# Maxima rows copied into the query tiles by ScalarE's DMA queue instead of SyncE's, in an attention and mixture-of-experts kernel

## The chip, the cores and the metric

One core of a Trainium2 chip runs the whole program. The core has five engines with instruction streams of their own: TensorE (PE, matmuls; PEld is its weight load), VectorE (DVE), ScalarE (ACT), GpSimd (POOL) and SyncE (SP), which here only issues transfers. DMA transfers are issued by an engine and carried out by 16 DMA engines. The metric is the device time in microseconds (us), the median of several runs; less is better. A profile is one execution recorded by the hardware, with a span of its own.

## What is computed

Two layers over x of shape (8, 512, 256) in float32: cross attention with 16 heads of width 16, then a feed-forward layer with 8 experts of which each token uses two.

```python
q = _split_heads(q_in @ Wq.T); k = _split_heads(mem @ Wk.T); v = _split_heads(mem @ Wv.T)
scores = jnp.einsum('bhqd,bhkd->bhqk', q, k) / jnp.sqrt(jnp.float32(D_HEAD))
scores = jnp.where(mem_mask, scores, -jnp.inf)
attn = jax.nn.softmax(scores, axis=-1)
out = jnp.einsum('bhqk,bhkd->bhqd', attn, v)          # then @ Wo.T
...
x = x + xattn(layernorm(x), ctx_1024, mask, Wq, Wk, Wv, Wo)
x = x + ffn(layernorm(x), Wg, W1, b1, W2, b2)   # top-2 of 8 experts, gelu, capacity per expert
```

## The kernel before

The attention runs batch by batch (8 batches of 512 tokens), the experts after it. A batch has 16 steps (STEPS), numbered 0 to 15: four groups of four heads (g = step // 4), and in each group four tiles of 128 keys. A step j computes, for the four heads of the group, the transposed scores of one key tile (`scores_t`, L570, into psT), then ScalarE's exponentials of them (`exp_step`, L782, into probs), and, one step behind, the product with V (`values`, L581, into psO).

The softmax needs each query's maximum before the exponential. It is computed from scores of its own, 49 rows deep and not transposed (`scores_max`, L557, into psMax), which run LEAD = 3 pairs of heads (six steps) ahead: in steps 0 to 9 they belong to the same batch, from step 10 on to the next one. They therefore need, from step 10 on, the next batch's Q and K in Qs and Ks. At the first of them TensorE waits for all staging copies:

```python
if qt == 0 and par == 1:
    if pair == 0:
        for i in range(2):
            pe.wait_ge(staged_q[i], QPARTS * (b + 1))
            pe.wait_ge(staged_k[i], KPARTS * (b + 1))
```

DVE reduces these scores to negated maxima (L910, negmax). A job named R0 to R3 (one for each group) lets TensorE transpose them (L614) and DVE split them into a high and a low part, mhi (L930) and mlo (L932), 16 x 128 each. `put_max` then copies them with four small transfers of 4 KB into two rows of the query tile Qs for each parity of head, so that the matmul L570 subtracts the maximum by itself. Each transfer increments the semaphore mrow[g]; L570 waits for it at the first step of group g.

Jobs are matmul work placed between the steps by a fixed table, JOBS: R1 stands in step 2, R2 in step 6, R3 in step 10, R0n (group 0 of the next batch) behind step 13. Others are the projections of the next batch (Q0n, K0n, K1n, Q1n in steps 3, 4, 5, 6; V), the output projection of the batch before (O0p, O1p in steps 7 and 8) and its gates (Lp, Pp in steps 12 and 15). The gates' arithmetic is spread over DVE's slots from step 12 on, and Pp (L638) waits for its result. All jobs share one bank, psM, and are numbered; the semaphore job_rd says how many were read out, and `number(...)` gives a job's number.

SyncE issues nearly all transfers of the attention, in one written order on one queue (q1). In a batch: od for group 3 of the batch before, xA, den and oT, cT, **the maxima of group 1**, xR (L455), rdend (L378, after DVE's reciprocal L1028), rb (L381, after rdend has landed), a weight chunk out and the next one in (L405, L399), the staging of Q half 0 (L342) and K half 0 (L348), od for group 0, K half 1, **the maxima of group 2**, weight chunks, Q half 1, od, **the maxima of group 3**, weight chunks, od, **the maxima of group 0 of the next batch**, weight chunks. Before each put_max it waits for its R job in job_rd. A staging copy moves 256 KB from 16 rows each.

ScalarE's stream in a step is four exponentials, and between them read-outs of jobs and the copies `split` (L819) of half a weight chunk from raw to whi, which wait for the chunk to land: chunk 0 in step 2, chunk 1 in step 6, chunk 2 in step 10, chunk 3 in step 13. ScalarE issues transfers of its own only once, behind the attention (L886, the expert biases, queue q10). The first batch (FIRST) has no work for a batch before it, and the last (LAST) none for a next one; LAST loads expert weights into Ws instead of staging.

Of the kernel before, what the change touches and what calls it, by code (L numbers as in the profile page):

```python
# [63 lines left out]
ONE, SROWS, TROWS = 3 * DH, 3 * DH + 1, 3 * DH + 3  # L64
# [36 lines left out]
def build(nc, x, ctxT, mask, WqT, WkT, WvT, WoT, Wg, W1, b1, W2, b2, out):  # L101
    with ExitStack() as ctx:
# [235 lines left out]
        def _(sp):  # L338
# [18 lines left out]

            def put_max(g, q):

                for par in range(2):  # L360
                    for a, part in enumerate((mhi, mlo)):
                        r = 64 * par + SROWS + a
                        sp.dma_start(Qs[r:r + 1, q, 2 * g:2 * g + 2, :],  # L363
                                     part[8 * par:8 * par + 8, g % 2, :]).then_inc(mrow[g], 16)

            def out_load(n):
# [66 lines left out]
            stage_q(1, 0)  # L433
            sp.wait_ge(job_rd, 8)
            put_max(0, 0)

            def body(b, kind, q):
# [10 lines left out]
                if kind != LAST:  # L448
                    sp.wait_ge(job_rd, num("V1") + 1)
                    sp.dma_start(cT[:, :, :], ctxT[b + 1].rearrange("(k p) n -> p k n", p=P)).then_inc(ct_in, 16)  # L450
                sp.wait_ge(job_rd, num("R1") + 1)
                put_max(1, q)
                if kind != FIRST:
# [27 lines left out]
                if kind != LAST:  # L481
                    sp.wait_ge(job_rd, num("K1n") + 1)
                    sp.sem_inc(sp_step, 1)
                    stage_k(b + 1, 1, 1 - q)
                sp.wait_ge(job_rd, num("R2") + 1)
                put_max(2, q)
                store_chunk(b, 0)
# [8 lines left out]
                store_out(1)  # L496
                sp.wait_ge(job_rd, num("R3") + 1)
                put_max(3, q)
                store_chunk(b, 1)
# [5 lines left out]
                store_out(2)  # L505
                if kind != LAST:
                    sp.wait_ge(job_rd, num("R0n") + 1)
                    put_max(0, 1 - q)
                store_chunk(b, 2)
# [265 lines left out]
        @block.scalar  # L775
        def _(act):
            def exp_step(b, j, hh):
                n = STEPS * b + j
# [48 lines left out]
            for n, name in enumerate(AHEAD[:-1]):  # L827
                job(-1, FIRST, name, n)

            def body(b, kind, q):  # L830
                names = jobs_of(kind)
                for j in range(STEPS):
                    amid, after = ([n for n in half if n in names] for half in JOBS[j])
                    for hh in range(G):
                        exp_step(b, j, hh)
                        if hh == 1 and j % QT == 0:
                            if j > 0:
                                out_copy(b, j // QT - 1)
                            elif kind != FIRST:
                                out_copy(b - 1, NG - 1)  # L840
# [579 lines left out]
```

## Time and profile before

| | us |
|---|---|
| median of 3 runs | 1438.57 |
| lowest and highest | 1437.48, 1447.39 |
| the profiled execution's own time | 1442.0 |
| its span in the profile | 1440.4 |
| PE busy | 1120.3 (78% of the span) |
| DVE busy | 757.0 (53%) |
| ACT busy | 556.0 (39%) |
| POOL busy | 532.1 (37%) |
| mean granted TensorE clock | 0.83 |

The granted clock has two levels, 1.00 (2.4 GHz) and 0.50 (1.2 GHz); a mean between them says how the time was divided. The attention's steps run from 70 us to 845 us of the span, the experts' tiles from about 938 us to the end. The median and the profiled execution differ by 3.4 us, so that a time worked out from the profile has to be moved by that much. Shares of busy time are means over both parts.

### The profile page before, as it was taken

Reading aid. Unit: us, or ns where it says so; the run is one execution under the profiler, and the core shown is the slowest. Engines: PE = TensorE matmul, PEld = TensorE weight load, DVE = VectorE, ACT = ScalarE, POOL = GpSimd, SP = SyncE. Lnnn points to the kernel's source line nnn. Section 1 sums busy time; section 2 is a strip of 40 time slices with the busy share of each in tenths; the row PEclk is TensorE's granted clock in tenths of the full one; section 3 lists DMA queues with packets and bytes.
Section 4 is the critical chain, followed back from the end, with each engine's and each line's share of the span. In section 5 each row is a group of like instructions: output and inputs, shape, how many; then the busy total and the mean of one; then the engine's idle time right before and its main releaser. Section 6 shows DMA issues by size and latency. Waiting matters only on the chain.

```text
span 1440.4 us, 23317 instructions
## 1 busy us (share of the span) xinstructions
PE 1120.3 (78%) x6146; PEld 707.2 (49%) x6147; DVE 757.0 (53%) x1451; ACT 556.0 (39%) x1057; POOL 532.1 (37%) x580
## 2 busy tenths in 40 slices
PE   4396869768577688688588633199999999999997
PEld 1132324233233243233233312088888888888886
DVE  2465755547456466466365312355555555555654
ACT  1065634435344355345255320033333333333332
POOL 3121312414214223214124131635555555555553
PEclk9588985977877778768666755599999999999999
DMA  7556783873954945935936747213453525222230
GB/s 174 56 90 140 196 161 113 156 173 98 166 137 114 181 105 160 154 118 145 140 125 208 292 126 275 105 23 83 114 134 85 124 52 136 42 35 37 36 40 9
DMA packets 89135, 175.03 MB, mean 122 GB/s; under 512 B 16868, under 2 KB 44396, under 8 KB 86772
## 3 DMA queue, kind: packets, MB, share of 16 engines
q1 hardware_dynamic: 67236, 141.55, 41.7%
q0 software_dynamic: 20544, 27.57, 9.9%
q10 hardware_dynamic: 1296, 5.24, 1.0%
q8 instruction: 23, 0.38, 0.1%
q14 instruction: 36, 0.29, 0.1%
HBM read 88.11 MB, written 61.23 MB: 104 GB/s over the span
## 4 chain that ended last, share of the span: by engine, by line
PE 52%; DMA 19%; DVE 8%; SPq 8%; issue 5%; DVEq 3%; ACT 2%; POOL 1%; POOLq 0%; ACTq 0%
PE psMax L738 13%; DMA Qs<-mlo 12%; PE psT L715 10%; PE psO L581 7%; PE psT L570 7%; SPq L363 3%; PE psMax L726 3%; DMA out<-y,meta_in 2%; PE psMax L557 2%; DVE negmax L910 2%; SPq L348 2%; PE psM L607 2%; DMA rdend<-rden 2%; PE psM L633 2%; PE psM L601 2%
## 5 line engine op out<-in xcount | busy, mean ns | idle before, releaser
L910 DVE TENSOR_REDUCE negmax<-psMax 128x2 f32<-128x1024 f32 x256 | 309.7, 1219 | 252.2 <-PE psMax L557 248.9
L782 ACT ACTIVATE probs<-psT 128x512 f32<-128x512 f32 x512 | 281.5, 597 | 307.2 <-PE psT L570 301.8
L570 PE MATMUL psT<-Qs,Ks 51*128 51x512 f32 x512 | 245.3, 554 | 157.8 <-DMA Qs<-mlo 109.6
L570 PEld LDWEIGHTS psT<-Qs,Ks 51*128 51x128 f32 x512 | 100.8, 230 | 333.7 <-issue 138.2
L557 PE MATMUL psMax<-Ks,Qs 49*128 49x512 f32 x512 | 234.0, 562 | 25.1 <-DMA Qs<-Qhi 18.3
L715 PE MATMUL psT<-Ws,XT 128*128 x852 | 229.6, 405 | 2.5 <-DVE XT L1180 1.3
L738 PE MATMUL psMax<-Ws,hT 128*128 x1704 | 221.8, 285 | 7.5 <-DVE hT L1192 7.5
L738 PEld LDWEIGHTS psMax<-Ws,hT 128*128 128x128 f32 x1704 | 208.4, 188 | 10.7 <-issue 10.7
L581 PE MATMUL psO<-probs,V 128*32 128x512 f32 x1024 | 176.2, 768 | 1.2 <-ACT probs L782 1.2
L715 PEld LDWEIGHTS psT<-Ws,XT 128*128 128x128 f32 x852 | 151.5, 190 | 29.4 <-issue 3.1
L877 ACT CAST hT<-psMax 128x512 fp32r<-128x512 f32 x142 | 76.3, 589 | 229.6 <-PE psMax L726 229.6
L1267 POOL TENSOR_TENSOR wlo<-raw,whi 128x1024 fp32r<-128x1024 f32 x32 | 75.6, 2362 | 196.3 <-ACT whi L819 196.1
L1386 POOL DMA_INDIRECT out<-y,meta_in x71 | 114.4, 1612 | 78.1 <-DVE y L1208 58.0
L1172 DVE TENSOR_TENSOR hb<-psT,b1r 128x512 f32<-128x512 f32 x142 | 98.0, 690 | 53.9 <-PE psT L715 49.4
L557 PEld LDWEIGHTS psMax<-Ks,Qs 49*128 49x128 f32 x512 | 94.8, 232 | 31.7 <-issue 20.8
L1192 DVE TENSOR_TENSOR hT<-psMax,hT 128x512 fp32r<-128x512 f32 x142 | 91.4, 686 | 17.4 <-ACT hT L877 15.6
L1245 POOL TENSOR_TENSOR r<-mv,mhalf 128x4 f32<-128x4 f32 x17 | 17.7, 1040 | 221.8 <-DVE mv L904 221.7
L1205 DVE TENSOR_TENSOR y<-psMax,b2r 128x256 f32<-128x256 f32 x71 | 30.1, 425 | 126.9 <-PE psMax L738 126.9
L1358 POOL DMA_INDIRECT meta_in<-table,rowidx x73 | 71.2, 976 | 58.9 <-POOL rowidx L1355 51.7
L872 ACT ACTIVATE hg<-hb 128x512 f32<-128x512 f32 x142 | 83.4, 629 | 6.7 <-DVE hb L1172 6.2
L1365 POOL DMA_INDIRECT X<-h2d,meta_in x71 | 70.0, 986 | 21.6 <-issue 20.7
L726 PE MATMUL psMax<-ident,hg 128*128 128x128 f32 x568 | 74.1, 273 | 0.7
(151 smaller groups left out, 1087.4 us busy)
## 6 DMA issues: line engine op xcount, KB each, us to landing
raw<-W SPq DMA_DIRECT2D x32, 512.0 KB, 7.3
wparts<-whi SPq DMA_DIRECT2D x32, 512.0 KB, 4.6
wparts<-wlo SPq DMA_DIRECT2D x32, 512.0 KB, 6.5
Ws<-wparts SPq DMA_DIRECT2D x16, 1024.0 KB, 12.8
Ws<-wparts SPq DMA_DIRECT2D x32, 512.0 KB, 4.1
Qs<-Qhi SPq DMA_DIRECT2D x32, 256.0 KB, 15.9
Ks<-Khi SPq DMA_DIRECT2D x32, 256.0 KB
od<-oraw SPq DMA_DIRECT2D x32, 256.0 KB, 6.3
```

The costliest lines, as they stand in the source:

```text
L557: last = nc.tensor.matmul(psMax[:, 2 * (qt % 2) + par, :], Qs[rows, q, pair, qt * P:(qt + 1) * P].bitcast(F32R), Ks[rows, q, pair, :].bitc ...
L570: nc.tensor.matmul(psT[:, hh % 2, :], Ks[rows, q, 2 * g + hh // 2, kt * P:(kt + 1) * P].bitcast(F32R), Qs[rows, q, 2 * g + hh // 2, :].bit ...
L581: last = nc.tensor.matmul(psO[32 * hh:32 * hh + 32, :], V[:, kt, g * G + hh, :], probs[:, j % 2, hh, :], start=(kt == 0), stop=(kt == QT - 1))
L715: last = nc.tensor.matmul(psT[:, half, :], XT[:, a, k, :].bitcast(F32R), Ws[:, bass.ds(slot, 1), w, at_:at_ + 512].bitcast(F32R), start=(k ...
L726: last = nc.tensor.transpose(psMax[:, 2 + half, k * P:(k + 1) * P], hg[:, c * P:(c + 1) * P], ident[:, :])
L738: last = nc.tensor.matmul(psMax[:, u % 2, 0:D], hT[:, a, c, :].bitcast(F32R), Ws[:, bass.ds(slot, 1), w, at_:at_ + D].bitcast(F32R), start ...
L782: nc.scalar.activation(probs[:, j % 2, hh, :], psT[:, hh % 2, :], ACT.Exp, scale=SCALE).then_inc(exp_rd, 1)
L872: nc.scalar.activation(hg[:, half * 512:(half + 1) * 512], hb[:, half * 512:(half + 1) * 512], ACT.Gelu).then_inc(h_g, 1)
L910: v.tensor_reduce(both[:, :, 4 * (pair % 2) + qt], psMax[:, 2 * (qt % 2):2 * (qt % 2) + 2, :], AX, ALU.max, negate=True).then_inc(max_rd, 1)
L1172: v.tensor_tensor(hb[:, half * 512:(half + 1) * 512], psT[:, half, :], b1r[:, bass.ds(e, 1), half * 512:(half + 1) * 512], ALU.add).then_i ...
L1192: v.tensor_tensor(hT[:, 1, cols, :].bitcast(F32R), psMax[:, 2 + half, :].rearrange("p (k n) -> p k n", k=4), hT[:, 0, cols, :], ALU.subtra ...
L1386: g.indirect_dma_start(out_rows, bass.IndirectOffsetOnAxis(ap=meta_in[:, u, 2:3].bitcast(U32), axis=0), y[:, u % 2, :], None, compute_op=A ...
```

## The change

`put_max` moves from SyncE's function to ScalarE's, with `act.dma_start` in place of `sp.dma_start`: the same four transfers, the same semaphores, on ScalarE's queue. ScalarE issues them behind the last exponential of steps 2, 6 and 10 (groups 1, 2 and 3) and behind the second exponential of step 14 (group 0 of the next batch), after a wait for the R job. The first batch's group 0 is issued ahead of the loop. In SyncE's stream the transfers and their waits for R jobs are gone, the rest stands in its old order.

```diff
--- before.py
+++ after.py
@@ -355,14 +355,6 @@
                 sp.dma_start(od[g * G:g * G + G, :, :].rearrange("h r n -> (h r) n"),
                              oraw[:, g % 2, :]).then_inc(o_out[g % 2], 16)
 
-            def put_max(g, q):
-
-                for par in range(2):
-                    for a, part in enumerate((mhi, mlo)):
-                        r = 64 * par + SROWS + a
-                        sp.dma_start(Qs[r:r + 1, q, 2 * g:2 * g + 2, :],
-                                     part[8 * par:8 * par + 8, g % 2, :]).then_inc(mrow[g], 16)
-
             def out_load(n):
 
                 sp.wait_ge(o_out[0], 32 * n)
@@ -431,8 +423,6 @@
             stage_k(0, 1, 0)
             sp.wait_ge(job_rd, 6)
             stage_q(1, 0)
-            sp.wait_ge(job_rd, 8)
-            put_max(0, 0)
 
             def body(b, kind, q):
                 num = lambda name: number(b, kind, name)
@@ -448,8 +438,6 @@
                 if kind != LAST:
                     sp.wait_ge(job_rd, num("V1") + 1)
                     sp.dma_start(cT[:, :, :], ctxT[b + 1].rearrange("(k p) n -> p k n", p=P)).then_inc(ct_in, 16)
-                sp.wait_ge(job_rd, num("R1") + 1)
-                put_max(1, q)
                 if kind != FIRST:
                     wait(sp, x1_done, 2 * (b - 1))
                     sp.dma_start(xR[:, :, :], ROWS4(b - 1)).then_inc(xr_in, 16)
@@ -482,8 +470,6 @@
                     sp.wait_ge(job_rd, num("K1n") + 1)
                     sp.sem_inc(sp_step, 1)
                     stage_k(b + 1, 1, 1 - q)
-                sp.wait_ge(job_rd, num("R2") + 1)
-                put_max(2, q)
                 store_chunk(b, 0)
                 load_chunk(b, 2)
                 if kind == LAST:
@@ -494,8 +480,6 @@
                     stage_q(1, 1 - q)
                 sp.wait_ge(o_copy, 4 * b + 2)
                 store_out(1)
-                sp.wait_ge(job_rd, num("R3") + 1)
-                put_max(3, q)
                 store_chunk(b, 1)
                 load_chunk(b, 3)
                 if kind == LAST:
@@ -503,9 +487,6 @@
                     load_quarters((0, 1), (2,))
                 sp.wait_ge(o_copy, 4 * b + 3)
                 store_out(2)
-                if kind != LAST:
-                    sp.wait_ge(job_rd, num("R0n") + 1)
-                    put_max(0, 1 - q)
                 store_chunk(b, 2)
                 if kind != LAST:
                     load_chunk(b + 1, 0)
@@ -774,6 +755,14 @@
 
         @block.scalar
         def _(act):
+            def put_max(g, q):
+
+                for par in range(2):
+                    for a, part in enumerate((mhi, mlo)):
+                        r = 64 * par + SROWS + a
+                        act.dma_start(Qs[r:r + 1, q, 2 * g:2 * g + 2, :],
+                                     part[8 * par:8 * par + 8, g % 2, :]).then_inc(mrow[g], 16)
+
             def exp_step(b, j, hh):
                 n = STEPS * b + j
                 if hh == 0:
@@ -827,12 +816,21 @@
             for n, name in enumerate(AHEAD[:-1]):
                 job(-1, FIRST, name, n)
 
+            act.wait_ge(job_rd, 8)
+            put_max(0, 0)
+
             def body(b, kind, q):
                 names = jobs_of(kind)
                 for j in range(STEPS):
                     amid, after = ([n for n in half if n in names] for half in JOBS[j])
                     for hh in range(G):
                         exp_step(b, j, hh)
+                        if hh == 3 and j in (2, 6, 10):
+                            act.wait_ge(job_rd, number(b, kind, f"R{(j + 2) // 4}") + 1)
+                            put_max((j + 2) // 4, q)
+                        if (j, hh) == (14, 1) and kind != LAST:
+                            act.wait_ge(job_rd, number(b, kind, "R0n") + 1)
+                            put_max(0, 1 - q)
                         if hh == 1 and j % QT == 0:
                             if j > 0:
                                 out_copy(b, j // QT - 1)
```

SyncE, a middle batch, from cT to the rb loads, before:

```order
L450 DMA cT<-ctxT 128x2x512 [waits job_rd]
L363 DMA Qs<-mhi 1x8x128 [waits job_rd]
L363 DMA Qs<-mlo 1x8x128
L363 DMA Qs<-mhi 1x8x128
L363 DMA Qs<-mlo 1x8x128
L455 DMA xR<-x 128x4x256
L378 DMA rdend<-rden 128x64 [waits den_rd]
L381 DMA rb<-rdend 128x1x512 [waits den_st]
```

The same place in the changed kernel:

```order
L440 DMA cT<-ctxT 128x2x512 [waits job_rd]
L443 DMA xR<-x 128x4x256
L370 DMA rdend<-rden 128x64 [waits den_rd]
L373 DMA rb<-rdend 128x1x512 [waits den_st]
```

xR, rdend and rb now follow cT without the wait for the R job and without the four copies.

ScalarE, steps 13 to 15 of a middle batch, before:

```order
L853 ACTIVATE small<-small 128x32 [waits shifted]
L782 ACTIVATE probs<-psT 128x512 [waits st_mm]
L819 CAST whi<-raw 128x512 [waits w_raw1,w_st1]
L782 ACTIVATE probs<-psT 128x512 [waits st_mm] x2
L819 CAST whi<-raw 128x512
L782 ACTIVATE probs<-psT 128x512 [waits st_mm,pv_mm]
L782 ACTIVATE probs<-psT 128x512 [waits st_mm] x3
```

And in the changed kernel:

```order
L771 ACTIVATE probs<-psT 128x512 [waits st_mm] x2
L808 CAST whi<-raw 128x512
L771 ACTIVATE probs<-psT 128x512 [waits st_mm,pv_mm]
L771 ACTIVATE probs<-psT 128x512 [waits st_mm]
L763 DMA Qs<-mhi 1x8x128 [waits job_rd]
L763 DMA Qs<-mlo 1x8x128
L763 DMA Qs<-mhi 1x8x128
L763 DMA Qs<-mlo 1x8x128
```

The four copies, the first with a wait for a job that DVE reads out, stand between the second and the third exponential of step 14. In steps 2 and 10 they stand behind the fourth exponential, ahead of the second L808 copy of the chunk; in step 6 ahead of the read-out of Q1n.

## Rows read from the trace of the kernel before

**Rows 1.** The list of waits: engine, line, waited for: us in total, times, longest.

```profile
ACT whi L819 <- DMA raw<-W: 33.9, 8, 7.2
...
PE psT L570 <- DMA Qs<-mlo: 109.6, 21, 11.5
...
PEld psT L570 <- DMA Qs<-mlo: 53.7, 12, 11.9
...
PE psM L638 <- DVE small L1010: 12.1, 7, 5.1
```

**Rows 2.** Timeline, TensorE, first matmul of groups 1, 2, 3 (batch 3), 2 (batch 7).

```profile
362.56 0.49 PE L570 MATMUL psT<-Qs,Ks 51*128 51x512 f32 x1 [1.84 <-DMA Qs<-mlo]
...
399.41 0.78 PE L570 MATMUL psT<-Qs,Ks 51*128 51x512 f32 x1 [10.28 <-DMA Qs<-mlo]
...
420.09 0.49 PE L570 MATMUL psT<-Qs,Ks 51*128 51x512 f32 x1 [2.12 <-DMA Qs<-mlo]
...
802.06 0.79 PE L570 MATMUL psT<-Qs,Ks 51*128 51x512 f32 x1 [7.34 <-DMA Qs<-mlo]
```

**Rows 3.** Timeline, SyncE's issues and DVE's reciprocal, batch 3.

```profile
353.82 0.39 SPq L450 DMA_DIRECT2D cT<-ctxT  x1
...
355.75 0.66 SPq L363 DMA_DIRECT2D Qs<-mhi  x1
...
356.93 0.54 DVE L1028 RECIPROCAL rden<-den 128x64 f32<-128x64 f32 x1
...
358.66 0.39 SPq L455 DMA_DIRECT2D xR<-x  x1
359.10 1.32 SPq L378 DMA_DIRECT2D rdend<-rden  x1
...
381.35 0.63 SPq L363 DMA_DIRECT2D Qs<-mlo  x1
...
389.87 0.64 SPq L342 DMA_DIRECT2D Qs<-Qhi  x1
```

**Rows 4.** Stretches: start:end length, busy by engine, PEclk, DMA share, GB/s.

```profile
367.00:406.00 39.00, 22.18 (x88) 9.18 (x88) 15.54 (x24) 11.93 (x22) 10.70 (x8) 0.74 1.04 178
399.40:405.60 6.20, 6.19 (x21) 2.87 (x22) 2.45 (x2) 2.82 (x5) 0.00 (x0) 0.50 1.03 146
410.80:420.10 9.30, 6.72 (x43) 2.78 (x42) 6.82 (x11) 6.71 (x13) 4.05 (x3) 1.00 0.44 156
420.10:442.90 22.80, 18.93 (x85) 8.61 (x85) 14.74 (x34) 10.03 (x20) 2.35 (x1) 0.63 0.36 121
126.40:132.90 6.50, 5.19 (x32) 1.62 (x32) 4.97 (x6) 4.74 (x9) 2.37 (x1) 1.00 0.04 13
132.90:146.20 13.30, 10.31 (x65) 3.26 (x66) 10.03 (x11) 9.86 (x20) 2.38 (x1) 1.00 0.52 185
```

**Rows 5.** DMA issues of 386 to 391 us: KB each, median us from issue to landing.

```profile
Qs<-Qhi SPq DMA_DIRECT2D x2, 256.0 KB, 19.7
```

**Rows 6.** Timeline, TensorE, first L557 of step 10 in batches 0 and 3.

```profile
126.38 0.51 PE L557 MATMUL psMax<-Ks,Qs 49*128 49x512 f32 x2 [1.80 <-issue]
...
411.02 0.55 PE L557 MATMUL psMax<-Ks,Qs 49*128 49x512 f32 x2
```

**Rows 7.** Instructions of the tile Qs: ns min/median/max, first and last start.

```profile
L363 SPq DMA_DIRECT2D Qs<-mhi x64: 620/655/1096, 66.2 to 817.0; - x64
L363 SPq DMA_DIRECT2D Qs<-mlo x64: 621/633/691, 67.0 to 818.1; - x64
```

**Rows 8.** Timeline, ScalarE, behind the attention.

```profile
892.55 0.23 ACT L853 ACTIVATE small<-small 128x32 f32<-128x32 f32 x1 [4.44 <-DVE small L985]
892.61 0.86 ACTq L886 DMA_DIRECT2D b1r<-b  x2
```

**Rows 9.** Timeline, steps 14 and 15 of batch 3: DVE, ScalarE, TensorE.

```profile
435.33 0.28 DVE L932 TENSOR_TENSOR mlo<-psM,mhi 16x128 fp32r<-16x128 f32 x1
...
436.02 0.60 ACT L782 ACTIVATE probs<-psT 128x512 f32<-128x512 f32 x1 [1.93 <-PE psT L570]
...
440.45 0.66 PE L638 MATMUL psM<-choice,upper 128*128 128x64 f32 x2 [1.79 <-DVE small L1010]
```

## The prediction

> **What bounds the kernel now.** I read the list of waits first, because the change moves transfers and not arithmetic. TensorE waited 109.6 us for the matmul L570 and 53.7 us for its weight load, almost all of it in front of a group, on the transfer of the maxima [rows 1]; a wait can stand under either name, so the two are nearly one sum. Then I followed one middle batch (batch 3, from 340 us to 443 us) in order of time. It has three such waits: 1.84 us ahead of group 1, 10.28 us ahead of group 2, 2.12 us ahead of group 3 [rows 2]. The long one comes back in each of the eight batches, 7.3 to 11.5 us, the last batch's being the shortest and 11.5 the longest of the list [rows 1, 2]. What makes it long is the queue: SyncE issued the four copies for group 2 by 382.0 us, but TensorE went on at 399.4 [rows 2, 3]. They stood behind seven staging transfers of Q and K, and the 16 DMA engines were full from 367 to 406 us, share 1.04 [rows 4].
>
> The question is what ends last once that wait is gone. Steps 8 and 9 follow it; in step 10 TensorE starts on the next batch's maxima (L557), which needs all of that batch's Q and K staged. The last staging copy was issued at 389.87 us and such copies took 19.7 us, so it landed at 409.6 us or, counted from the end of the issue, 410.2 [rows 3, 5]. TensorE's first L557 of step 10 ran at 411.02 us [rows 6]. **The staging lands just as TensorE arrives.** A wait of 10 us stands in front of a gate that opens 11.4 us later anyway. In batch 0, which has the same gate, TensorE already stood 1.80 us before L557 [rows 6]. So the eight long waits, some 79 us together, can't be gained by bringing the maxima sooner, except in the last batch, which stages nothing.
>
> **The change part by part.** *Issuing on ScalarE.* 128 issues of 620 to 1096 ns, median 0.64, leave SyncE [rows 7]; from the first of four, at 355.75, to xR behind them, at 358.66, is 2.9 us, of which four issues and the gaps between them are 2.7 [rows 3]. ScalarE's only issues in the trace (L886) took 0.43 us each, two in 0.86 [rows 8]. They are of another shape; a shape as wide took SyncE 0.39 for xR against 0.63 for a row of maxima [rows 3], so I take SyncE's 2.7 us for four and keep 1.7 as the lower bound. ScalarE's queue began issuing 0.06 us after the 0.23 us activation L853 had begun [rows 8]: an issue does not wait for the exponential ahead of it to end, so up to 0.5 us of the 2.7 is hidden and 2.2 us is what the following exponential is late, unless DVE's mlo is the later.
>
> *Group 1 (behind step 2).* The exponentials of step 3 come 2.2 us later, the wait of 1.84 us ahead of group 1 goes: nothing in a middle batch. What follows at step 6 is ScalarE's wait for a weight chunk, 33.9 us in eight waits [rows 1], which covers the rest. But SyncE is freed: xR was issued at 358.66, behind the maxima, and could go right behind cT, 4.3 us sooner; rdend at 359.10 could go when the reciprocal is done, 357.5, so 1.6 us sooner [rows 3]; the rb loads, the weight chunk and the staging stand behind its landing on SyncE. From there the engines are full, so the whole stretch up to the gate of step 10 moves by what its start moves. I take 1.9 us, nearest to the 1.6 of rdend; the bounds are 0 and 4.3. In six middle batches (1 to 6): minus 11.4 us.
>
> *Group 2 (behind step 6).* ScalarE is idle there until TensorE's Q job is done, so its four issues cost nothing in a middle batch, and SyncE's weight transfers go 2.7 us sooner into a full queue, which helps nobody. TensorE runs steps 8 and 9 early and then stands some 9 us before L557. So the idle time moves behind step 9, and with it the clock. After the wait of 10.28 us the granted clock was 0.50, the 1.2 GHz level, from 399.4 to 405.6, with TensorE busy 6.19 of 6.20 us; the steps that ran at it were covered by the gate. Steps 10 and 11 ran at 1.00, the 2.4 GHz level: 6.72 us busy in 9.30 [rows 4]. Put 6.2 us at half clock there: they do 3.1 of the 6.72, the other 3.6 run full, 9.8 us in all if nothing else is waited for. That is 0.5 over the 9.3, although the wait of 2.12 ahead of group 3 is in the 9.3 and gone from the 9.8.
>
> The Trainium skill (TensorE: Matmul & The Clock Gate, HAM oscillation) tells of kernels in which each wait for a transfer returns the array to its lower clock, so that work after each wait runs cold. The trace agrees: the stretch behind the wait of 10 us is at 0.50 [rows 4]. Without that rule the clock would be full in steps 10 and 11, they would take 7.2 us plus 2.2 of ScalarE's issues, and six batches would come out 8.4 us under the sum below.
>
> *Group 3 (behind step 10).* The four issues make step 11's exponentials up to 2.2 us late, partly beneath TensorE's slow stretch. Steps 10 and 11 then take between 9.8 and 12.0; I take 10.8, 1.5 over before. Six times: plus 9.0 us.
>
> *Group 0 of the next batch (behind step 14's second exponential).* ScalarE has to wait for mlo, done at 435.61; four issues end at 438.36, where the next exponentials began at 436.02 [rows 9]: 2.35 us late, at half clock, with nothing of ScalarE's to cover it. TensorE's P job a step later stands for the gates' DVE work, 1.79 us in batch 3 [rows 9]. The list has 12.1 us in seven waits, 5.1 the longest and in the last batch [rows 1]: 7.0 in the six middle ones, and they swallow that much. Six times 2.35 less 7.0: plus 7.1 us.
>
> *Batch 0* has no P work and no long slack. Q and K jobs come 2.2 us later through ScalarE, but SyncE issues the last stage freely: the gate opens 1.5 us later. Its steps 10 and 11 took 6.5 us from the gate, 5.19 busy, at full clock [rows 4]; at half clock for 6.2 us that is 8.3, with some insertion 9.3: plus 2.8. Group 0 adds 1.7. Plus 6.0 us.
>
> *Batch 7* stages nothing: the 7.34 us [rows 2] go, as does the 1.9 of the earlier chunk; ScalarE's issues give back 1.5 and group 3 another 0.5. Minus 7.3 us.
>
> **The sum:** -11.4 + 9.0 + 7.1 + 6.0 - 7.3 = +3.4 us. The profiled execution took 1442.0 us (span 1440.4), 3.4 above the median of 1438.57; so 1445.4 against it and **1442 us** as a median. The experts' part from 938 us is untouched.
>
> **The rivals.** *Holes keep the clock down (slower).* Every insertion leaves TensorE idle for about 2 us. In batch 0 the last four steps ran at 1.00 and took 13.3 us; in batch 3 the same four, behind a 2.12 us wait, ran at 0.63 and took 22.8, gates included [rows 4]. If the clock falls behind each insertion, the 10.31 us of TensorE work in batch 0's last four steps become 20.6, 8 us more than those steps took; a middle batch pays 12.0 for steps 10 and 11 (+2.7), the full 2.35 for group 0, and 2 us in steps 0 to 3 beyond what the chunk's wait covers, less 1.9: +5.2, six times 31. With batch 0 at +14 and batch 7 at -6: +39, 1477 us. It decides where a hole in step 3 or 11 is followed by 0.50 in steps that have no wait behind them. For it: batches 1 to 6 already do this behind group 3. Against: batch 0 stood 1.8 us and stayed at full clock. Chance 0.21.
>
> *The own queue brings the maxima no sooner (same).* If ScalarE's copies land with the transfers that SyncE has in flight, the wait of 10 us stays, moved by 1.9. Nothing then stands before step 10, and steps 10 and 11 stay at full clock: 9.3 - 2.1 + 2.6 = 9.8. Six times (-1.9 + 0.5), plus 7.1, batch 0 +4.9, batch 7 -1.4: +2.2, **1441 us**. No ScalarE copy ran beside a full SyncE queue in this trace. The Trainium skill has both sides: DMA: Bandwidth & Descriptors (Queues, rings and completion order) lets each engine take turns between queues, and lets a semaphore's increment land only after all earlier writes of that engine, across queues; and its opening page, Trainium Kernel Development and Optimization, says that issuing from several engines only saves issue time. Chance 0.15.
>
> *The gate moves far (faster).* If xR's whole 4.3 us pass to the staging and group 3's issues vanish beneath the slow clock, a middle batch gains 4.3 - 0.5 - 1.2 = 2.6, six times 16; batch 0 +4, batch 7 -9: -21, 1418 us. Chance 0.13. *The long waits go in full*: 79 us less the insertions, 1375 us; it needs staging that lands 10 us sooner through full engines. Chance 0.03.
>
> **The numbers.** 0.48 for the forecast. Here 1% (14 us) is about what a measurement can tell from no change. Faster by over 1%: the last two, 0.15. Slower by over 1%: the clock rival and a little of the forecast's own spread, 0.25. Same 0.60. The range, 1419 to 1465, leaves out the full gain and the upper half of the clock rival.
>
> **What the profile will show.** Right, if L570's wait on the maxima shrinks from 109.6 us to under 20, if in its place TensorE stands 7 to 11 us before L557 in step 10 on the Q staging, and if PEclk is low behind that. ScalarE's issues should take 0.62 to 0.70 us; the rb loads should be issued about 2 us sooner after cT. Wrong, if step 8 still starts 17 us after the copies (the second rival), if the staging lands more than 3 us sooner after the batch's start, or if the clock is 1.00 throughout steps 10 and 11.

## The result, and the profile after

The changed kernel takes **1446.97 us** (median of 20 runs, 1437.15 to 1463.36); the kernel before took 1441.1 in the 20 runs beside it (1429.71 to 1452.51). The ratio is 1.0054, 95% interval 1.0028 to 1.0081: half a percent slower, 4 to 12 us, less than the 1% that was called no change, and near the forecast of 3.4 us more. The profiled executions lie further apart, 1454.1 against 1440.4 us of span, since single executions scatter by about 1%.

One line of the page, the granted clock in 40 slices of the span:

```profile
PEclk9586786776875876876766855599999999999999
```

The list of waits of the changed kernel:

```profile
PEld psT L551 <- ACT probs L771: 165.6, 177, 4.6
...
PE psT L551 <- ACT probs L771: 69.2, 70, 4.3
...
PE psT L551 <- DMA Qs<-mlo: 45.8, 13, 7.7
...
PE psMax L538 <- issue: 36.3, 7, 9.1
...
PEld psT L551 <- DMA Qs<-mlo: 27.9, 8, 8.0
...
ACT whi L808 <- DMA raw<-W: 17.2, 7, 4.4
...
PE psM L619 <- DVE small L1008: 5.1, 1, 5.1
```

L551 is the old L570, L538 the old L557. The wait on the maxima fell from 109.6 to 45.8 us (its weight load's from 53.7 to 27.9 [rows 1]), and a wait that was 2.4 us in all stands in its place: 36.3 us in seven waits in front of the next batch's maxima. "Issue" means that the profile names no releaser; the test with light staging below shows what it is. The wait of TensorE's weight load for exponentials grew from 134.8 to 165.6 us and the matmul's from 48.0 to 69.2: the insertions (the blocks of issues that now stand between ScalarE's exponentials) are in these. ScalarE's wait for weight chunks fell from 33.9 to 17.2 us, and the one for the gates (12.1 before, 5.1 of it in the last batch) is gone, all but that 5.1.

The timeline of TensorE: the first matmul of group 2 in batch 3 and in batch 7, and the first L538 of step 10 in batches 0, 1 and 3.

```profile
412.89 0.79 PE L551 MATMUL psT<-Qs,Ks 51*128 51x512 f32 x1 [6.16 <-DMA Qs<-mlo]
...
816.13 0.50 PE L551 MATMUL psT<-Qs,Ks 51*128 51x512 f32 x1 [1.04 <-DMA Qs<-mlo]
...
128.82 0.51 PE L538 MATMUL psMax<-Ks,Qs 49*128 49x512 f32 x2 [0.93 <-issue]
...
223.69 0.80 PE L538 MATMUL psMax<-Ks,Qs 49*128 49x512 f32 x2 [9.13 <-issue]
...
430.32 0.80 PE L538 MATMUL psMax<-Ks,Qs 49*128 49x512 f32 x2 [5.33 <-issue]
```

Against [rows 2, 6]: 10.28 became 6.16 us and 7.34 became 1.04, but the gate of step 10, where TensorE had not stood in batch 3, now costs 5.33. Over batches 1 to 6 steps 4 to 7 shrank by 50 us (219.0 to 169.1, first L570 or L551 of a step to that of another), and the stretch from the first matmul of step 10 to the gate grew by 36 (2.2 to 38.4).

The transfers of batch 3 show what the gate waits for: issues at 397.79 (wparts), 398.80 (raw) and 408.94 (the last copy of Q), with us from issue to landing:

```profile
wparts<-whi SPq DMA_DIRECT2D x1, 512.0 KB, 17.2
...
raw<-W SPq DMA_DIRECT2D x1, 512.0 KB, 25.3
...
Qs<-Qhi SPq DMA_DIRECT2D x1, 256.0 KB, 21.2
```

The last staging copy of Q landed at 430.1 us, and the first maxima matmul of step 10 started at 430.32.

Stretches of batch 0 from the gate, and of batch 3 from group 2, with the columns of [rows 4]:

```profile
128.80:136.50 7.70, 5.56 (x32) 1.74 (x33) 4.36 (x6) 4.51 (x9) 1.73 (x1) 0.97 0.26 96
136.50:156.30 19.80, 17.39 (x67) 5.19 (x67) 10.49 (x11) 10.34 (x20) 2.99 (x2) 0.50 0.26 94
...
401.60:412.90 11.30, 5.14 (x27) 2.21 (x25) 4.75 (x8) 2.66 (x5) 0.72 (x1) 0.80 1.06 163
424.50:430.30 5.80, 0.49 (x2) 0.17 (x1) 0.95 (x3) 1.08 (x2) 0.00 (x0) 0.94 1.00 204
430.30:441.00 10.70, 10.29 (x40) 3.83 (x40) 5.37 (x8) 4.89 (x10) 3.68 (x3) 0.55 0.42 148
441.00:464.10 23.10, 18.44 (x87) 7.43 (x86) 16.05 (x37) 10.85 (x22) 2.90 (x3) 0.62 0.23 81
```

In batch 3 TensorE stands from 424.5 to 430.3 with the DMA engines at share 1.00, then does steps 10 and 11 at 0.55 in 10.7 us, where [rows 4] has 9.3 at 1.00 (9.1 counted from the gate). In batch 0 the last four steps ran at 0.50 and took 19.8 us, where they took 13.3 at 1.00.

Now the issues. Tile Qs (ns min/median/max, first and last start):

```profile
L763 ACTq DMA_DIRECT2D Qs<-mhi x64: 627/627/1306, 66.3 to 828.3; - x64
L763 ACTq DMA_DIRECT2D Qs<-mlo x64: 627/627/1270, 67.6 to 829.6; - x64
```

ScalarE at group 2 and in step 14, with DVE's mlo and TensorE's P job, in batch 3:

```profile
400.98 0.63 ACTq L763 DMA_DIRECT2D Qs<-mlo  x1
...
454.77 0.28 DVE L930 TENSOR_TENSOR mlo<-psM,mhi 16x128 fp32r<-16x128 f32 x1
455.08 0.64 ACTq L763 DMA_DIRECT2D Qs<-mhi  x1
...
457.81 1.08 ACT L771 ACTIVATE probs<-psT 128x512 f32<-128x512 f32 x2 [4.27 <-issue]
458.46 0.79 PE L551 MATMUL psT<-Qs,Ks 51*128 51x512 f32 x1 [2.60 <-ACT probs L771]
461.55 0.69 PE L619 MATMUL psM<-choice,upper 128*128 128x64 f32 x2
```

The last copy for group 2 was issued by 401.61 and TensorE went on at 412.89: 11.3 us later, where it was 17.4 from SyncE; the DMA engines were full meanwhile (the stretch 401.6 to 412.9 above). Most of the 11.3 us is time before the copies move: their 64 packets began at 408.9 us, 7.3 behind the last issue, and ended at 410.3. So it was for group 2 in each of batches 1 to 6 (6.6 to 7.8 us), where for groups 3 and 0 the first packet moved while the four were still being issued. In step 14 the next exponentials start 2.76 us after mlo is done, before it was 0.41 [rows 9]: the 2.35 us exactly. The P job has no wait left.

SyncE in batch 3, for [rows 3]:

```profile
374.09 0.40 SPq L440 DMA_DIRECT2D cT<-ctxT  x1
374.70 1.63 SPq L443 DMA_DIRECT2D xR<-x  x1
377.74 0.34 SPq L370 DMA_DIRECT2D rdend<-rden  x1
383.33 1.23 SPq L373 DMA_DIRECT2D rb<-rdend  x2
```

The rb loads follow cT by 9.2 us. Before, they were issued at 364.96, 11.1 behind cT: 1.9 sooner, the value taken.

### The profile page after: what moved, and what is told of

The parts are those of the page before. It is cut to its first block, busy times and chain, and to the rows that moved or that the text cites. A ratio compares the mean times of both kernels' runs of the same rounds, so it can differ in the third digit from the quotient of the medians.

```text
span 1454.1 us, 23317 instructions
## 1 busy us (share of the span) xinstructions
PE 1154.7 (79%) x6146; PEld 710.2 (49%) x6147; DVE 757.2 (52%) x1451; ACT 556.8 (38%) x1057; POOL 531.4 (37%) x580
## 3 DMA queue, kind: packets, MB, share of 16 engines
q10 hardware_dynamic: 3344, 5.77, 1.1%
## 4 chain that ended last, share of the span: by engine, by line
PE 56%; DMA 19%; issue 6%; DVE 6%; ACTq 4%; ACT 4%; DVEq 2%; SPq 1%; POOL 1%; POOLq 0%
PE psMax L719 14%; PE psT L696 11%; PE psO L562 8%; PE psT L551 8%; DMA Qs<-mlo 6%; DMA raw<-W 6%; ACTq L763 4%; PE psMax L707 3%; DMA rdend<-rden 3%; ACT probs L771 3%; PE psMax L538 2%; PE psM L588 2%; PE psM L603 2%; PE psM L614 1%; DVE negmax L908 1%
## 5 line engine op out<-in xcount | busy, mean ns | idle before, releaser
L551 PE MATMUL psT<-Qs,Ks 51*128 51x512 f32 x512 | 258.5, 580 | 115.2 <-ACT probs L771 69.2
L538 PE MATMUL psMax<-Ks,Qs 49*128 49x512 f32 x512 | 248.1, 589 | 58.4 <-issue 36.3
L551 PEld LDWEIGHTS psT<-Qs,Ks 51*128 51x128 f32 x512 | 106.6, 239 | 308.0 <-ACT probs L771 165.6
L562 PE MATMUL psO<-probs,V 128*32 128x512 f32 x1024 | 192.4, 835 | 1.2 <-ACT probs L771 1.2
L538 PEld LDWEIGHTS psMax<-Ks,Qs 49*128 49x128 f32 x512 | 101.4, 241 | 65.4 <-issue 57.1
L1170 DVE TENSOR_TENSOR hb<-psT,b1r 128x512 f32<-128x512 f32 x142 | 98.1, 691 | 53.7 <-PE psT L696 51.3
L1363 POOL DMA_INDIRECT X<-h2d,meta_in x71 | 69.8, 983 | 21.6 <-issue 20.7
```

The source lines that it names most:

```text
L538: last = nc.tensor.matmul(psMax[:, 2 * (qt % 2) + par, :], Qs[rows, q, pair, qt * P:(qt + 1) * P].bitcast(F32R), Ks[rows, q, pair, :].bitc ...
L551: nc.tensor.matmul(psT[:, hh % 2, :], Ks[rows, q, 2 * g + hh // 2, kt * P:(kt + 1) * P].bitcast(F32R), Qs[rows, q, 2 * g + hh // 2, :].bit ...
L562: last = nc.tensor.matmul(psO[32 * hh:32 * hh + 32, :], V[:, kt, g * G + hh, :], probs[:, j % 2, hh, :], start=(kt == 0), stop=(kt == QT - 1))
L1170: v.tensor_tensor(hb[:, half * 512:(half + 1) * 512], psT[:, half, :], b1r[:, bass.ds(e, 1), half * 512:(half + 1) * 512], ALU.add).then_i ...
```

## The experiments

Times are medians; each ratio is against the kernel before in runs on the same chip, with its 95% interval. "To the gate" is from a batch's first step to its first maxima matmul of step 10, summed over batches 1 to 6: 413.1 us before, 408.2 in the changed kernel.

**Group 0 back on SyncE.** In the changed kernel, SyncE takes back the last site:

```diff
+                if kind != LAST:
+                    sp.wait_ge(job_rd, num("R0n") + 1)
+                    put_max(0, 1 - q)
...
-                        if (j, hh) == (14, 1) and kind != LAST:
-                            act.wait_ge(job_rd, number(b, kind, "R0n") + 1)
-                            put_max(0, 1 - q)
```

> The changed kernel with group 0's maxima alone back on SyncE (groups 1, 2 and 3 stay on ScalarE). My theory: those four issues cost 2.35 us in a middle batch less 1.2 us that the P job's wait swallows, and the whole 13.3 to 19.8 us stretch in batch 0, where they also left a hole behind which the clock was low. So 7 to 14 us faster than the changed kernel, 1433 to 1440 us against 1441 of the kernel before; batch 0's last four steps at 15 us or less. Rival (the holes of groups 1 and 3 alone hold the clock down): the stretch from step 12 on stays as long as in the changed kernel and the time stays above 1443.

1441.54 us, 1.0012 [0.998, 1.0043]; 5 us faster than the changed kernel, where 7 to 14 were expected. The last four steps of batches 1 to 6 went from 146.1 back to 131.3 us, 9 below the 140.3 of the kernel before: in single profiles group 0's insertion costs 15 us next to a kernel that has the other three. The medians differ by 5.4. But batch 0's last four steps, for which 15 us or less were expected, stayed as slow as in the changed kernel:

```profile
129.40:149.10 19.70, 17.36 (x66) 5.17 (x66) 10.46 (x11) 10.31 (x20) 3.00 (x2) 0.50 0.26 95
```

Whatever lowers the clock there is not group 0's insertion, which this kernel lacks.

**Group 2 alone on ScalarE.** The changed kernel with SyncE taking back groups 0, 1 and 3:

```diff
...
-                        if hh == 3 and j in (2, 6, 10):
+                        if hh == 3 and j == 6:
...
```

> Only group 2's maxima on ScalarE's queue, the other three on SyncE as before. Theory (the staging gate stands behind the wait): the wait ahead of group 2 shrinks from 10 to about 5 us, and 3 to 5 us appear ahead of step 10's first maxima in each middle batch; the gate opens when it did in the kernel before, since xR and rdend are still behind group 1's maxima. Batch 7 gains about 7. Steps 10 and 11 cost 0 to 1 us more through the clock. Time between -7 and 0 us of the kernel before. Rival (the shorter wait is worth its size): 6 x 5 + 7 = 37 us faster, 1404.

1432.05 us, 0.9933 [0.990, 0.9966]. Group 2's wait held most of the 109.6 us, yet moving its copies alone gives 10 us (up to 7 were expected). Two rows of its list of waits:

```profile
PE psT L568 <- DMA Qs<-mlo: 61.3, 15, 7.6
...
PE psMax L555 <- issue: 37.0, 6, 7.5
```

The gate takes back the rest; to the gate it is 414.8 us, what it was. Steps 10 and 11, with idle time ahead of them and no insertion, take 62.5 us over batches 1 to 6, 8.9 more than before, and half clock holds 8 to 11 us of each; in batch 3 the whole stretch:

```profile
412.20:423.30 11.10, 10.83 (x40) 4.07 (x40) 5.74 (x8) 5.36 (x10) 4.02 (x3) 0.50 0.49 176
```

The last four steps give 9 back (131.1 for 140.3), and batch 7 is 7 us shorter: the profile shows the gain in the last batch and none in the middle ones. The one useful move gives 0.7%, and the three others together cost about 15 us (1432.05 against 1446.97, from different sets of runs). Batch 0's last four steps, with no insertion before them:

```profile
130.80:144.10 13.30, 10.31 (x65) 3.26 (x66) 10.04 (x11) 9.87 (x20) 2.38 (x1) 1.00 0.49 172
```

**Two copies for four.** In the changed kernel both parities go in one transfer, so the insertion is half as long:

```diff
-        MROWS = 16 * 4
+        MROWS = 16 * 2
...
-                for par in range(2):
-                    for a, part in enumerate((mhi, mlo)):
-                        r = 64 * par + SROWS + a
-                        act.dma_start(Qs[r:r + 1, q, 2 * g:2 * g + 2, :],
-                                     part[8 * par:8 * par + 8, g % 2, :]).then_inc(mrow[g], 16)
+                for a, part in enumerate((mhi, mlo)):
+                    r = SROWS + a
+                    act.dma_start(Qs[r:r + 65:64, q, 2 * g:2 * g + 2, :], part[:, g % 2, :]).then_inc(mrow[g], 16)
```

> The changed kernel with two copies for each group in place of four (both parities of head in one, 8 KB each; bytes the same). Each block of issues on ScalarE falls from 2.6 to 1.3 us if an issue costs 0.63 us whatever its size. Theory: groups 0 and 3 are the ones that cost, 1.3 us each in about 14 places less what is covered, so 8 to 16 us faster than the changed kernel, 1431 to 1439. Rival (the hole is the wait for the job, not the issues): no more than 3 us faster than the changed kernel.

1422.88 us, 0.9879 [0.9833, 0.9925]: 24 us below the changed kernel, more than the 8 to 16 that were expected. Batch 0 shows behind what the clock fell. ScalarE and TensorE at group 3's insertion, changed kernel:

```profile
131.44 0.63 ACTq L763 DMA_DIRECT2D Qs<-mhi  x1
...
134.08 0.62 ACT L808 CAST whi<-raw 128x512 fp32r<-128x512 f32 x1 [1.81 <-issue]
...
135.25 0.50 PE L551 MATMUL psT<-Qs,Ks 51*128 51x512 f32 x1 [1.42 <-ACT probs L771]
```

And with two copies, where the window is batch 0's last four steps:

```profile
127.17 0.52 ACTq L762 DMA_DIRECT2D Qs<-mhi  x1
...
128.28 0.62 ACT L806 CAST whi<-raw 128x512 fp32r<-128x512 f32 x1 [0.28 <-issue]
...
130.76 0.47 PE L551 MATMUL psT<-Qs,Ks 51*128 51x512 f32 x1 [0.31 <-ACT probs L769]
...
130.80:144.20 13.40, 10.44 (x67) 3.32 (x67) 10.54 (x11) 10.15 (x20) 2.93 (x2) 1.00 0.38 139
```

Four issues leave TensorE a hole of 1.42 us, and the clock behind it is 0.50 for four steps (it fell at 136.1 us, 0.9 behind the hole); two issues leave 0.31 us, and it stays at 1.00. In the code nothing else of these steps differs. The other kernels here agree: all four with four copies of group 3 on ScalarE (this one, group 0 back on SyncE, the early staging and the light one below) have this hole in batch 0, 1.42 or 1.43 us, and a fall within 2.2 us behind it; the nine others have no fall in steps 10 to 12. But a hole of that size does not decide it alone. Every kernel has another one in batch 0's step 13, in front of the job R0n. The kernel before, where the clock stayed at 1.00 behind it up to 176.8 us, and the light kernel before (L621 at 136.62, 1.44 us), from the fall to the end of the batch:

```profile
139.98 0.27 PE L614 MATMUL psM<-ident,negmax 128*16 128x128 f32 x1 [1.45 <-DVE negmax L910]
...
138.00:145.10 7.10, 6.49 (x30) 1.85 (x22) 3.64 (x4) 3.46 (x8) 1.42 (x1) 0.50 0.55 197
```

What else has to come together for a fall is open.

**Idle time alone.** The kernel before, with four issues of ScalarE at each of the four places that move nothing useful (4 KB to DRAM each):

```diff
+                wait(act, scrapped[site], 64 * b)
+                for i in range(4):
+                    act.dma_start(scrap[site, i], ident[0:8, :]).then_inc(scrapped[site], 16)
```

> The kernel before, its maxima on SyncE, with four more copies of 4 KB (from a constant tile into a scratch tensor that nothing reads) issued by ScalarE in each of the four places of the change, without the wait for the job. It is the insertion alone, 31 blocks of 2.6 us, with none of what SyncE gains. Theory: groups 1 and 2 are covered by waits that still stand, groups 3 and 0 cost 1.5 and 1.2 us in a middle batch, and batch 0 pays 5 to 10: 20 to 30 us slower than before, 1461 to 1471, which the earlier gate and batch 7's gain would then bring down to the +6 us measured for the change. Rival (what was gained by SyncE is nothing): the time equals that of the changed kernel, 1445 to 1449.

1449.3 us, 1.0052 [1.0018, 1.0085]. The expected 1461 to 1471 was missed; the time lies by that expectation's rival (1445 to 1449). But the test was weaker than meant:

```profile
452.20 0.28 ACTq L783 DMA_DIRECT2D scrap<-ident  x1
...
452.51 1.14 ACTq L783 DMA_DIRECT2D scrap<-ident  x3
```

A block is 1.45 us instead of 2.6, since these issues took 0.28 to 0.38 us. It shows that half the idle time costs some 8 us, and little clock in batch 0 (1.9 us longer); what full blocks cost without the moved copies it does not test.

**Light staging, in both kernels.** In batches 1 to 6 half 1 of Q is staged with 32 KB instead of 256 KB for each of its three copies, and in every batch weight chunk 2 loads 64 of 1024 columns. This leaves those values out of the result. If the gate is the staging, it opens sooner, and only then does the change pay:

```diff
+                        sp.dma_start(Qs[64 * par + r:64 * par + r + DH, q, 0, :],
+                                     part[0:DH, par, :]).then_inc(staged_q[par], 16)
...
+                    sp.dma_start(raw[:, 0, 0:64], chunk_of(e, c)[:, 0, 0:64]).then_inc(w_raw[0], 16)
...
-                    stage_q(1, 1 - q)
+                    stage_q(1, 1 - q, 1 if kind == MID else NP)
```

> The kernel before (maxima on SyncE) with a lighter queue behind group 2's maxima: in batches 1 to 6 the second half of the Q staging copies 16 rows of 2 KB in place of 128 (32 KB for 256, three copies), and the third weight chunk loads 64 of 1024 columns in every batch. What it leaves out: those staged Q values and weights are wrong, the rest of the program is unchanged. 1.1 MB leave the queue, all of it issued behind group 2's maxima. Theory: the wait ahead of group 2 stands in front of the gate of step 10, so opening the gate 6 to 9 us sooner gains nothing here: within 12 us of the kernel before. Rival (the staging alone bounds the batch): 30 us or more faster.

> The changed kernel (maxima on ScalarE) with the same lighter queue and the same parts left out. Theory: TensorE stood 5.9 us in the mean ahead of step 10's first maxima in batches 1 to 6, 36 us in all, and steps 10 and 11 took 11 us more in sum behind that hole; with the gate open these go, so 30 to 45 us faster than the changed kernel, and clearly faster than the light kernel before. Rival (another wait takes its place at once): no more than 10 us between the two light kernels.

Kernel before with it: 1433.63 us, 0.9929 [0.9893, 0.9964]. Changed kernel with it: 1401.92, 0.9754 [0.9696, 0.9811], the two beside the same runs. Without the light staging the change costs 6 us; with it, it gains 32. The kernel before gains little from light staging because its wait stands in front of the gate. To the gate: 406.8 and 363.6 us. The light changed kernel's list of waits has no matmul waiting on "issue" at the maxima (L545 there); what is left of the maxima's own wait:

```profile
PE psT L558 <- DMA Qs<-mlo: 43.0, 11, 7.7
```

**This settles the gate**: the gain went into the staging of the next batch and the weight chunk that stands ahead of it in the queue.

The light changed kernel also has the insertions with no idle time ahead of the gate. Its steps 10 and 11 take 57.8 us over batches 1 to 6, against 53.5 in the light kernel before: the insertion alone costs 4.3 us, at nearly full clock (here batch 4):

```profile
490.50:499.80 9.30, 7.22 (x44) 3.06 (x43) 6.44 (x11) 6.23 (x12) 4.02 (x3) 0.94 0.34 115
```

**Two copies, on SyncE.** The kernel before with the edit of "Two copies for four", on `sp`.

> The kernel before, maxima on SyncE's queue, with two copies for each group in place of four. It tells how much of the 24 us that two copies brought over the changed kernel is the copies' number alone. Theory: on SyncE only the waits ahead of groups 1 and 3 shrink, by 1.3 us each, and xR goes 1.3 us sooner: 8 to 20 us faster than the kernel before, 1421 to 1433. Rival (it was ScalarE's time that counted): within 5 us of the kernel before.

1400.79 us, 0.9731 [0.9681, 0.9781], far below the 1421 to 1433 that were expected: a saving of 42 us without moving anything to ScalarE.

```profile
L362 SPq DMA_DIRECT2D Qs<-mhi x32: 501/548/589, 66.4 to 776.0; - x32
L362 SPq DMA_DIRECT2D Qs<-mlo x32: 501/538/557, 67.1 to 776.5; - x32
```

Group 2's wait is hardly smaller; in the timeline of batch 3 it is 9.56 us, and group 3's is 0.42 where it was 2.12 [rows 2]:

```profile
383.48 0.78 PE L568 MATMUL psT<-Qs,Ks 51*128 51x512 f32 x1 [9.56 <-DMA Qs<-mlo]
...
402.35 0.49 PE L568 MATMUL psT<-Qs,Ks 51*128 51x512 f32 x1 [0.42 <-DMA Qs<-mlo]
```

To the gate: 399.0 us, 14 less, and all of that in steps 0 to 3 (124.9 to 109.2). The steps from the gate to 11 lost 8 us, the last four 15. The waits ahead of groups 1 and 3 fell from 25 to 7 us over batches 1 to 6, and the mean granted clock from the first step of batch 0 to the last of batch 7 rose from 0.76 to 0.80 (some 365 and 295 us at half clock). The copies don't land sooner after their issue: for group 3 of batch 3 TensorE goes on 2.9 us after the last of two issues, and went on 2.3 us after the last of four; the two take 1.2 us to issue where the four took 3.2. So the direct gain is the shorter issue, and the rest of the 42 us goes with the higher clock. That the missing waits raised the clock fits this, but no run shows it by itself.

**Order of SyncE's transfers.** Staging Q half 1 ahead of the weight chunks, in three kernels: the changed one (four copies), the one with two copies on ScalarE, and one with two copies and group 2 alone on ScalarE:

```diff
+                if kind != LAST:
+                    sp.wait_ge(job_rd, num("Q1n") + 1)
+                    stage_q(1, 1 - q)
                 store_chunk(b, 0)
                 load_chunk(b, 2)
...
-                if kind != LAST:
-                    sp.wait_ge(job_rd, num("Q1n") + 1)
-                    stage_q(1, 1 - q)
```

> The changed kernel, four copies on ScalarE, with nothing altered but SyncE's order: the second half of the Q staging ahead of step 6's weight chunks. Theory: the 38 us that TensorE stood ahead of step 10's first maxima in batches 1 to 6, and the 11 us that steps 10 and 11 took more behind them, shrink by more than half: 20 to 40 us faster than the changed kernel, 1407 to 1427. Rival (the chunk's wait takes all of it): within 5 us of 1447.

1422.14 us, 0.9844 [0.9795, 0.9892]: 25 us below the changed kernel. Its wait at the gate is all but gone,

```profile
PE psMax L538 <- issue: 1.4, 3, 1.0
```

and to the gate it takes 374.3 us instead of 408.2. But from the gate to step 12 it stayed at 63.7 us (64.7) and the last four steps came to 156.4 (146.1). It is not the clock that holds steps 10 and 11 there. In batch 4, with the same columns as above, and ScalarE in step 10:

```profile
509.90:520.70 10.80, 6.81 (x41) 2.75 (x41) 6.18 (x9) 6.23 (x12) 4.03 (x3) 0.99 0.79 299
...
513.28 0.62 ACT L808 CAST whi<-raw 128x512 fp32r<-128x512 f32 x1 [2.01 <-DMA raw<-W]
```

The staging now goes ahead of weight chunk 2, so ScalarE waits for the chunk in step 10, 0.8 to 2.0 us in each of batches 1 to 6 (9.4 together), its exponentials come later, and the insertion follows. The light changed kernel, which has the insertion without this wait, took 57.8. The idle time of the gate has been exchanged for a wait for the chunk. With two copies and the same order (next kernel) it is 46.6, with almost nothing of that wait in step 10.

> The changed kernel with two copies for each group, and in SyncE's order the second half of the Q staging ahead of the weight chunks of step 6 (chunk 0 out, chunk 2 in) in place of behind them. Theory: the staging no longer has 1.5 MB ahead of it, the gate of step 10 opens 5 us sooner or more, until ScalarE's wait for chunk 2 in step 10 takes its place; 10 to 25 us faster than with two copies alone (1423). Rival (the chunk's own wait takes all of it): within 5 us of 1423.

1396.24 us, 0.9688 [0.9642, 0.9733]: 27 us below two copies on ScalarE in the old order (from different sets of runs).

> Two copies for each group; group 2's maxima on ScalarE's queue, where ScalarE is idle, groups 1, 3 and 0 on SyncE's, where a block of issues delays no exponential. Theory (the gate of step 10 stands): against two copies on SyncE alone (1401) the wait ahead of group 2 shrinks by 5 us in each batch and 4 to 6 us appear ahead of step 10 in the middle ones, steps 10 and 11 cost 1.5 us more through the clock; only batch 7 gains: 1392 to 1402. Rival (the earlier group 2 is worth its size): 1370 or less.

Two copies, group 2 alone on ScalarE, old order: 1403.68 us, 0.9725 [0.9674, 0.9776]. It is no faster than two copies on SyncE alone (1392 to 1402 was expected), and the wait at the gate is back:

```profile
PE psMax L553 <- issue: 14.0, 6, 4.4
```

> The same with the second half of the Q staging ahead of step 6's weight chunks. Theory: with the gate open the shorter wait counts, 5 us in six batches on top of 1401, and no block of issues costs anything: 1365 to 1382, the fastest of all. Rival (chunk 2's landing takes the place of the gate in step 10): 1390 or more.

The same with the early staging: **1379.97 us, 0.9552 [0.9503, 0.9601]**, the fastest of all. So moving group 2 to ScalarE is worth nothing measurable while the gate stands behind it; the early staging, which opens the gate, brings 24 us there. How much of the 24 the early staging would bring with all copies left on SyncE was not run, so what the moved queue adds to it isn't shown.

## Why the prediction came out as it did

*Right, and shown.* The gate takes over: most of the long waits' 50 us in steps 4 to 7 came back as 36 us ahead of step 10. The idle time took the low clock behind it: 10.7 us for steps 10 and 11 in batch 3 against 10.8 forecast; over six batches plus 11.1 for plus 9.0. The split of that term was off, though: idle time was to cost 3.0 of the 9.0 and costs 8.9 by itself (group 2 alone), as half clock holds 8 to 11 us there and not 6.2; the insertion was to cost 6.0, and costs 4.3 by itself (the light kernels) and 2.2 on top of the idle time. The Trainium skill (TensorE: Matmul & The Clock Gate, HAM oscillation) describes work behind a wait running cold; the trace agrees, 0.55 in 430.3 to 441.0. Group 0's 2.35 us for the exponentials, the P job's slack, the rb loads' 1.9 us, ScalarE's 0.627 us for an issue, and batch 7 (minus 6.6, forecast minus 7.3) held as well. The rival that lets the long waits go in full is out, and so is the far gate.

*Near by luck: steps 12 to the end.* Plus 7.1 was forecast, plus 5.8 came, but as two things that nearly cancel. With group 0 back on SyncE these steps are 14.8 us shorter, so its insertion costs twice the forecast: the 2.35 us of delay were right, and what the clock does behind them was put at nothing (112.7 us at half clock in these steps, 89.9 without the insertion). Against it, a kernel in which TensorE stands at the gate takes 9 us less there than the kernel before (131.3 and 131.1 against 140.3), for which the forecast had no term. These are single profiles.

*Mis-sized: the moved start.* The term of minus 11.4 us for batch start to gate measured minus 4.9. Batches 2 to 6 gave 2.2 us each, near the 1.9; batch 1 lost 6.2, most of it in its steps 0 to 3: 20.7 us at a mean clock of 0.83, where the kernel before took 15.8 at 1.00. Group 0's insertion is not the cause: with group 0 back on SyncE they take 20.6 us at 0.83 too. The low clock that began behind group 3's insertion in batch 0 reached into batch 1 (to 160.0 us, 3.7 behind its start), and 3.4 us more of it followed behind group 1's insertion. The working passed over this.

*Failed: the sizing of batch 0.* Plus 6.0 was forecast, plus 9.5 came, and in another place: the steps up to the gate and 10 and 11 cost 1.8 and 1.1 (forecast 1.5 and 2.8), but the last four 6.4 instead of 1.7. The clock rival named this mechanism with 8 us and I set it aside because batch 0 had stood 1.80 us and kept its clock [rows 4, 6]. The hole behind the insertion, 1.42 us, was shorter and still was followed by 0.50. One stand without a fall is no proof for another place. The rival's full 31 us for the middle batches did not come, since those steps ran at 0.63 already [rows 4] and ran at 0.62 after; but its mechanism is at work there too, in group 0's 14.8 us above.

*Failed: how soon own-queue copies land.* I expected L570's wait on the maxima to end under 20 us and TensorE to stand 7 to 11 us at the gate. It was 45.8, and 4.1 to 9.1 us in the middle batches. TensorE went on 11.3 us after the last issue, sooner than the 17.4 from the old queue but far from at once. The Trainium skill (DMA: Bandwidth & Descriptors, Queues, rings and completion order) lets each DMA engine take turns between queues; the trace agrees: the copies let TensorE go on at 412.89 us, and the weight transfers that SyncE had issued before them, at 397.79 and 398.80, landed at 415.0 and 424.1. What it shows beside this is that they passed the queue late: 7.3 of the 11.3 us went by before their first packet. The error hardly shows in the sum: what group 2 did not save, the gate did not take back. The second rival was half right here. (The queue ahead of the four copies in the kernel before held eleven staging transfers, not the seven of the working; no term uses the count. The two "faster" chances add up to 0.16, not 0.15.)

The spans of the two profiled executions differ by 13.7 us; the batches give 12.1 (middle) + 9.5 (batch 0) - 6.6 (batch 7) = 15.0. The forecast's terms fall short of that by 11.6, of which the moved start is 6.5 and batch 0 3.5: both misses lie on the same side, and no other miss makes up for them. The forecast of +3.4 still lies near the +5.9 of the medians, because the profiled execution of the changed kernel took 1455.75 us itself, 8.8 above the median of its runs. How a typical execution divides over these terms isn't known, so that the number came out this near is in part luck.

## What to carry to other kernels

A long wait in front of a gate is worth only what the gate leaves: look for the next thing that opens, here the staging, and change its order with the wait. An issue moved to a busy engine costs its time and, with four in a row, the clock behind it; fewer, larger copies and a better order on the queue were worth 42 and 24 us, the moved queue at most 10 while the gate stood (32 with the light staging). When the order is changed, look at what it sends back: here the staging that went first made ScalarE wait for its weight chunk. Move only those copies whose engine stands idle there.

## What the hardware showed that was not expected

- An issue's time differed with the transfer: 0.627 us on ScalarE for 4 KB into a row of Qs, 0.52 for 8 KB into two rows, 0.28 to 0.38 for 4 KB to DRAM. It does not wait for the exponential ahead of it: in batch 0 the first issue for group 3 began at 131.44 us, and the exponential that stands before it in ScalarE's order at 131.68.
- Four small copies issued on a second queue beside full DMA engines let TensorE go on 11.3 us after the last issue: 7.3 us passed before their first packet, and 1.4 until their last. Two copies of 8 KB in the same place (batch 3) began to move 8.3 us after the last issue and took 4.0. For the same bytes ScalarE's queue moved 3344 packets with four copies for each group and 2448 with two.
- A hole of 1.42 us on TensorE was followed by half clock for 24 us in batch 0, and all four kernels that have it there show a fall behind it; behind one of 0.31 us the clock did not fall. Other holes of 1.44 us were followed by a fall in two kernels and by none in the kernel before.
- Two copies of 8 KB for four of 4 KB took 42 us off on SyncE. The shorter waits ahead of groups 1 and 3 are 18 us of it over batches 1 to 6; a part of the rest goes with a higher clock, and its cause is open.
